# The offset convolution of the last image's units on rows stacked by DMA

**Trace summary.** The page is one execution under the profiler, slowest core; times in us unless marked ns, Lnnn a source line. Parts: engine busy times, 40 slices in busy tenths (PEclk is TensorE's granted clock), DMA queues, the critical chain, the costliest instruction groups (busy, mean ns, idle before and its releaser), DMA issues.

```text
span 6810.3 us, 154383 instructions
## 1 busy us (share of the span) xinstructions
PE 4694.4 (69%) x62060; PEld 2603.1 (38%) x62061; DVE 4301.5 (63%) x5672; ACT 2602.5 (38%) x4591; POOL 4391.9 (64%) x4258
## 2 busy tenths in 40 slices
PE   2344368887888788878887888788888888882100
PEld 2232234444444444444444444444444444442000
DVE  3545467777777777777777777777777773442221
ACT  1111134444444444444444444444444443441001
POOL 2777777777777777777777777777777760000530
PEclk8555579997999799978997998789989987886555
DMA  3122122212221222122212221212221110004127
GB/s 106 28 56 59 33 58 61 63 37 62 60 60 40 64 59 60 41 65 54 60 45 65 54 60 45 65 48 60 51 52 36 36 33 24 6 7 165 53 64 225
DMA packets 339324, 394.85 MB, mean 58 GB/s; under 512 B 78296, under 2 KB 213848, under 8 KB 337240
## 3 DMA queue, kind: packets, MB, share of 16 engines
q1 hardware_dynamic: 202968, 241.20, 11.8%
q0 software_dynamic: 135680, 143.93, 9.3%
HBM read 231.15 MB, written 152.11 MB: 56 GB/s over the span
## 4 chain that ended last, share of the span: by engine, by line
PE 39%; POOL 17%; DVE 16%; issue 10%; DVEq 6%; DMA 5%; ACT 5%; PEldq 1%; SPq 1%; ACTq 0%; PEld 0%; POOLq 0%
POOL big L561 15%; PE ps L1395 11%; PE ps L1406 7%; PE ps L1415 5%; PE ps L1429 4%; PE ps L1302 3%; PE ps L1333 2%; POOL big L582 2%; DVEq L993 2%; ACT big L711 2%; PE ps L1381 2%; DVE big L1020 2%; ACT big L692 2%; DVE big L992 2%; DVE big L986 1%
## 5 line engine op out<-in xcount | busy, mean ns | idle before, releaser
L561 POOL DMA_INDIRECT big<-kv_table,big x4096 | 4242.1, 1036 | 1354.2 <-issue 1244.0
L1395 PE MATMUL ps<-big,cst 32*64 32x256 f32 x18432 | 968.6, 430 | 294.7 <-ACT big L692 137.0
L1020 DVE TENSOR_TENSOR big<-big,ps 128x512 f32<-128x512 f32 x1152 | 722.9, 683 | 663.8 <-PE ps L1395 660.1
L692 ACT ACTIVATE big<-ps 128x512 f32<-128x512 f32 x1152 | 605.1, 597 | 1083.6 <-PE ps L1395 1079.9
L1395 PEld LDWEIGHTS ps<-big,cst 32*64 32x64 f32 x18432 | 515.3, 146 | 868.0 <-issue 812.6
L1406 PE MATMUL ps<-big,wgt 128*128 128x512 f32 x1152 | 719.2, 715 | 1.6 <-issue 1.6
L644 ACT ACTIVATE big<-big 128x1024 f32<-128x1024 f32 x256 | 270.6, 1057 | 909.0 <-DVE big L986 908.9
L1415 PE MATMUL ps<-big,wgt 128*128 128x512 f32 x1152 | 539.9, 616 | 31.8 <-DVE gm L862 22.3
L956 DVE TENSOR_TENSOR big<-big 128x1024 f32<-128x1024 f32 x256 | 314.0, 1227 | 349.8 <-DMA big<-kv_table,big 329.9
L1429 PE MATMUL ps<-big 64*32 64x144 f32 x16384 | 400.0, 332 | 119.5 <-DVE big L1029 70.1
L1343 PE MATMUL ps<-cst,big 128*128 128x128 f32 x2048 | 327.0, 312 | 217.4 <-ACT big L644 217.2
(11 more groups left out here) (151 smaller groups left out, 6503.8 us busy)
## 6 DMA issues: line engine op xcount, KB each, us to landing
kv_table<-big SPq DMA_DIRECT2D x64, 1024.0 KB, 6.7
big<-kv_table,big POOLq DMA_INDIRECT x4096
big<-x SPq DMA_DIRECT2D x128, 256.0 KB
xn_dram<-big SPq DMA_DIRECT2D x8, 2112.0 KB
y_dram<-big SPq DMA_DIRECT2D x65, 256.0 KB, 2.0
x_dram<-big SPq DMA_DIRECT2D x64, 256.0 KB
big<-y_dram SPq DMA_DIRECT2D x32, 512.0 KB, 4.2
big<-x_dram SPq DMA_DIRECT2D x32, 512.0 KB, 5.5
```

The source lines that it names most:

```text
L561: pool.indirect_dma_start(gat[:, n % GB, s, :], None, kv_entries[m % 2], bass.IndirectOffsetOnAxis(ap=idx[:, j * NS + s:j * NS + s + 1], a ...
L692: act.activation(wide[:, r], ps[:, bank["wide", e * KG + r], :], ACT.Copy).then_inc(wide_ev, 1)
L1020: dve.tensor_tensor(samp.rearrange("p (b m k) s -> p m b k s", b=NB, m=KG)[:, r, b:b + 2, k], wide[:, r].rearrange("p (b s) -> p b s", b=2 ...
L1395: ins = pe.matmul(ps[a * 64:(a + 1) * 64, bank[name, e * KG + r], b * NQ * PP:(b + 1) * NQ * PP] .rearrange("p (q s) -> p q s", s=PP), c(n ...
```

**Starting point.**

| what | before |
|---|---|
| time, median of 3 runs | 6813.91 us (6810.95 to 6815.48) |
| profiled execution: its time, its span | 6812.08 us, 6810.3 us |
| TensorE (PE) busy | 4694.4 us, 69% of the span |
| VectorE (DVE) busy | 4301.5 us, 63% |
| ScalarE (ACT) busy | 2602.5 us, 38% |
| GpSimd (POOL) busy | 4391.9 us, 64% |
| 5800 to 5850 us (last image): PE, DVE, ACT busy | 44.27, 20.63, 20.62 us of 50 |
| the same 50 us: granted TensorE clock, DMA | 0.93 of full speed, 7 GB/s |

**Reference program.**

```python
x = x + attention(_gn(x))      # 8x8 windows, keys and values bilinearly sampled at learned positions
x = x + conv(_gn(x))           # deformable 3x3 convolution, then batch norm and ReLU

def _deform_conv(x, w_off, b_off, w, b):
    off = conv3x3(x, w_off) + b_off            # 32 channels -> 27: 9 taps x (dy, dx) and 9 masks
    o1, o2, m = jnp.split(off, 3, axis=1)
    ...                                        # positions, four bilinear corners, times sigmoid(m)
    out = jnp.einsum('bckhw,ock->bohw', val * mask, w)
    return out + b
```

**Modification.** For m = 8, quads 1 to 7, the nine taps are replaced by twelve products: for each of three kernel columns `kx` and four strips, 96 rows (three kernel rows of 32 channels) by 32 output columns, over 512 columns, written to 32 partitions of the same bank. Their input `stk`, two buffers, holds a unit's rows three times, shifted by one row, and is filled by three DMA loads a unit from the normalised image `xn_dram`, which gets a zero row above and below each image. The weights `wo3` are loaded once. The products stand in steps 1 to 3 where the nine taps stood in steps 1 to 5.

```diff
-        xn_dram = nc.dram_tensor("xn_dram", (B, C, H * PADW), F32).ap()
+        xn_dram = nc.dram_tensor("xn_dram", (B, C, (H + 2) * PADW), F32).ap()
...
+        stk = [part("gat")[:, 0:NB * TS * PADW],
+               big[:, at["ks"][0]:at["ks"][0] + NB * TS * PADW]]
+        wo3 = part("w4")[:, 0:3 * CO]
...
+            def rows_of(m, i):
+
+                for ky in range(3):
+                    sp.dma_start(stk[i % 2][ky * C:(ky + 1) * C],
+                                 bass.AP(xn_dram.tensor, xn_dram[m, 0, (i * TS + ky) * PADW:].offset,
+                                         [[(H + 2) * PADW, C], [SR * PADW, NB], [1, TS * PADW]])).then_inc(rows_in[i % 2], 16)
...
+                    if m == B:
+                        sp.wait_ge(o_out, B * NWS)
+                        sp.dma_start(wo3[0:3 * C], far_const[0:3 * C, 0:3 * CO]).then_inc(s_const, 16)
+                        sp.wait_ge(xn_stored, 16 * m)
+                        sp.wait_ge(s_const, 48)
+                        rows_of(m - 1, 1)
+                        rows_of(m - 1, 2)
                     if unit:
                         y_out(m - 2, NU - 1, n)
...
+                if m == B and q + 2 < NU:
+                    sp.wait_ge(cof_mm, n + 2)
+                    rows_of(m - 1, q + 2)
...
             load(0)
+            sp.wait_ge(zero_ready, 1)
+            for g in range(G):
+                for row in (0, H + 1):
+                    sp.dma_start(xn_g[g, :, row * PADW:(row + 1) * PADW], pad[:, 0]).then_inc(edges_stored, 16)
...
+                def offset_taps(kx):
+
+                    for s in range(NB):
+                        ins = pe.matmul(ps[s * CO:(s + 1) * CO, ACC, :].rearrange("p (t r q) -> p t r q", r=TS, q=TS),
+                                        wo3[0:3 * C, kx * CO:(kx + 1) * CO],
+                                        stk[q % 2][0:3 * C].rearrange("p (s r w) -> p s r w", s=NB, r=TS)
+                                        [:, s, :, kx + 1:kx + 1 + W].rearrange("p r (t q) -> p t r q", q=TS),
+                                        start=(kx == 0), stop=(kx == 2))
+                    if kx == 2:
+                        ins.then_inc(cof_mm, 1)
...
-                taps = {1: 0, 2: 2, 3: 4, 4: 6, 5: 8}
+                taps = {} if m == B else {1: 0, 2: 2, 3: 4, 4: 6, 5: 8}
...
+                        if m == B and not edge and 1 <= k <= 3:
+                            if k == 1:
+                                pe.wait_ge(rows_in[q % 2], 48 * ((q + 1) // 2))
+                                pe.sem_inc(pe_turn, 1)
+                            offset_taps(k - 1)
```

More of the change, by code:

```diff
@@ L68 @@
          "xw": NWS // 2 * 8, "yw": 2 * NWS // 2 * 8, "hb": 2}
-FAR = {"ones": P, "strip": NB, "pxk": K2, "pyr": TS * K2, "urow": NUF, "wcv": 3 * C}
+FAR = {"wo3": 3 * CO, "ones": P, "strip": NB, "pxk": K2, "pyr": TS * K2, "urow": NUF, "wcv": 3 * C}
 WEIGHT = {"wq": 2 * 2 * C, "wkv": NB * HEADS * KV, "kvb": NB * HEADS * KV, "wos": NB * 4 * HEADS, "osb": 4 * HEADS, "qb": 2,
@@ L130, in program @@
         xn_g = xn_dram.rearrange("(g b) c e -> g (b c) e", g=G)
+        xn_rows = slice(PADW, (H + 1) * PADW)
         st_g = st_dram.rearrange("(g b) c s k -> g (b c) (s k)", g=G)
@@ L253, in program @@
         pad_in, halo_in, xn_stored = sem("pad_in"), sem("halo_in"), sem("xn_stored")
+        edges_stored, rows_in = sem("edges_stored"), [sem("rows_in0"), sem("rows_in1")]
         cof_mm, off_ev, pos_ready = sem("cof_mm"), sem("off_ev"), sem("pos_ready")
@@ L441, in quad @@
                         sp.wait_ge(pad_in, m)
+                        if m == 1:
+                            sp.wait_ge(edges_stored, 64)
                         sp.dma_start(pad[C:P, 0:2, 2:W + 2], pad[0:3 * C, SR:SR + 2, 2:W + 2]).then_inc(halo_in, 16)
@@ L447, in quad @@
                     if rows:
-                        sp.dma_start(strips(xn_dram[m - 1]),
+                        sp.dma_start(strips(xn_dram[m - 1, :, xn_rows]),
                                      pad[:, 2:SR + 2].rearrange("p r q -> p (r q)")).then_inc(xn_stored, 16)
@@ L486, in _ @@
             sp.wait_ge(st_stored, 16 * B)
-            sp.wait_ge(s_const, 48)
+            sp.wait_ge(s_const, 64)
             meet(sp, "sp")
@@ L501, in load_pad @@
                 def load_pad():
-                    sp.dma_start(fpad[:, 2:H + 2].rearrange("p r q -> p (r q)"), xn_g[g]).then_inc(fpad_in[g], 16)
+                    sp.dma_start(fpad[:, 2:H + 2].rearrange("p r q -> p (r q)"), xn_g[g, :, xn_rows]).then_inc(fpad_in[g], 16)
                     sp.wait_ge(fpad_in[g], 16)
@@ L1679, in far_constants @@
     put("urow", np.broadcast_to(np.arange(NUF) * TS, (P, NUF)))
+    wo = np.zeros((3, C, 3, CO), np.float32)
+    wo[:, :, :, :NO] = a["L1_conv_w_off"].transpose(2, 1, 3, 0)
+    put("wo3", wo, 3 * C)
     put("wcv", a["L1_conv_w"].reshape(C, C, 3, 3).transpose(3, 1, 2, 0).reshape(3 * C, 3 * C), 3 * C)
```

**After the run.** New time over old: 0.9969, so close to no change.

The changed kernel takes 6790.16 us (median of 12 runs, 6765.89 to 6806.80) where the kernel before takes 6812.75 us (12 runs, 6799.31 to 6817.69): 22.6 us less, a ratio of 0.9969 with a 95% interval of 0.9960 to 0.9978. The profiled execution took 6790.17 us.

The account below looks back on a forecast made before the run. TensorE was taken to bound the sampling stage of seven units: 10.6 us of taps become 4.1 us, less 0.8 us given back, so 5.7 us a unit, 40 us for seven; 6814 - 40 = 6774 us, range 6754 to 6796 us.

Parts of the forecast that it names:

- the pace of the sampling stage: Last image, quads 1 to 7: TensorE sets it, with nine taps of 1.18 us, about 10.6 us a unit on the path.
- A group of four column-tiled products: Replacing taps in the sampling stage: about 1.36 us of TensorE each, three 4.1 us, relieving TensorE of 6.5 us a unit.
- the hand-overs: Between TensorE, ScalarE and VectorE, in steps losing all taps: about 2.5 us a step; two such steps give back 0.8 us.
- 5.7 us a unit: Gain left in each of quads 1 to 7 after 0.8 us of the 6.5 us is given back.
- The first load of rows: Stacked rows, loaded after the normalised image's store: only this load may come a few microseconds late; others a unit ahead.
- the sum, seven times 5.7 us: Whole forecast gain over the last image's seven units without attention: 40 us, from 6814 to 6774 us.
- The prediction's way to the other side: Slower case, sampling stage: spreads stay at 1.93 us, twelve cost 10.7 us a unit more; about 6871 us, chance 0.05.
- more gaps: Slower case's reason: TensorE, idling more often, stays at the pace of 1.93 us a spread and 2.01 us a tap.

**Why the prediction was right in direction and nearly twice too large.**

The main cause of the outcome: the change takes 6.2 us out of each unit in which TensorE keeps its full clock but for a few microseconds (52.0 to 45.8 us), but the column-tiled products that replace the full ones do not bring the clock back once it has fallen to half, and the longer time at half takes about half of the gain (21.8 of 43.4 us). The kernel became 22.6 us faster, from 6812.75 to 6790.16 us, where 40 us were forecast. (A tap is one full product of 128 x 128 of the offset convolution, a spread the 24 narrow instructions of TensorE that make sampling weights; a unit has nine taps before the change and twelve spreads.)

Point by point:

- TensorE was said to set the pace of the sampling stage, with nine taps of 1.18 us on the path. The trace after agrees: over the seven units the offset convolution fell from 84.7 to 33.7 us of TensorE, and the units got shorter with it.
- A group of four column-tiled products was put at 1.36 us, from narrow products elsewhere in the kernel. It took 1.09 to 1.19 us at the full clock: four narrow products cost what one full tap costs. The Trainium skill, "TensorE: Matmul & The Clock Gate", Part 3, says that products in different column tiles overlap in the array; this trace agrees, 8 instructions of 0.6 us and more in 1.09 us.
- In the steps left without taps, the hand-overs were to stretch a step to about 2.5 us. Measured: 2.62 us from one set of VectorE's products to the next.
- So 5.7 us a unit were forecast, and the short units, which lose little clock, gave 6.2 us.
- The first load of rows was feared to come a few microseconds late. It did not; the new products never wait.
- The step that failed is the sum, seven times 5.7 us: it took every unit to run at the same share of full clock as before. In the profiled execution four of seven units kept the half clock for about 40 us, in place of three with 14 to 20 us and one with 10 us before, and took 56.4 us, 10.6 over a short one; before, long ones were up to 7 us over. Worked out from the units' times: the excess over short units was 387.4 - 7 x 52.0 = 23.4 us before and 365.8 - 7 x 45.8 = 45.2 us after. The 21.8 us between the two are what is missing from 7 x 6.2 = 43.4 us, which leaves 21.6 us. That the 6790.16 us still lie within the stated 6754 to 6796 us is luck as far as the clock goes: the sum had no term for its loss.
- The prediction's way to the other side, TensorE staying at the pace of 1.93 us a spread, is what happened, in part of the units. Its reason, more gaps, was wrong: in stretch after stretch of 4 us TensorE was busy for 4.00 us and the clock stayed at 0.50. It was also priced too high: 8.2 us a unit over the units of before, where a long unit took 56.4 us, 4.4 us over a short one of before; a group of tiled products took 1.94 us at half.

That the clock is the cause, and that it depends on the kind of product, was shown by four runs. With four unused full products added to each unit in TensorE's waits and among the distance products, the changed kernel took 6742.1 us, 48 us less than without them, and the clock mostly stayed at its full level. The kernel before with the same additions took 6786.4 us: with the clock held in both, the change is worth 44 us by the medians (27 us in the seven units of the two traces, where the changed kernel still lost some clock; its two units without any loss took 44.4 and 44.7 us, six of the seven in the kernel before 50.4 to 51.0 us). With three full products of the same length in place of the twelve tiled ones, six taps left out and the row loads kept, the seven units took 333.8 us in place of 365.8 us, and the half clock ended after 14 us at most. With six full products added to the sampling steps, the units took 385.2 us, as before the change (387.4 us), and the kernel 6815.7 us. So neither the loads nor the hand-overs took the gain.

The Trainium skill, "TensorE: Matmul & The Clock Gate", Part 1, says that a monitor sets the clock by how busy TensorE has been of late. Where busy means having instructions in work, this trace disagrees: between 5808 and 5828 us TensorE was never idle, and 1.2 GHz is what it was granted. The measurement decides: in these runs it mattered which products made it busy.

Left open: which property of the products it is (the rows and columns they use, or how their instructions overlap), since only full ones were tried in place of the tiled ones. Not every narrow product leaves the clock low: in all four long units it came back in the sampled values, products of 64 x 32, ahead of the convolution's full ones. Nor do the runs show why some units have the clock back after 3 to 7 us and others do not. That the wider scatter after the change (6766 to 6807 us, against 6799 to 6818 us) is the number of long units in a run, at 10.6 us each, would fit, but was only argued: just one execution of each kernel was profiled.

**What to carry to other kernels.**

When full products are replaced by tiled ones, check the granted clock over stretches of a few microseconds around them, and not only the busy time saved: here the neighbours, unchanged, took 16.7 us longer. A product whose result nobody uses, put where TensorE waits anyway, can be worth more than the work it adds: four a unit gave 26 us in the kernel before and 48 us in the changed one. And price a change separately for units at either level of the clock, with how many there are of each.

**What the runs showed of the hardware.**

- In the long units of the changed kernel TensorE stayed at the half clock for 37 to 41 us. For 23.8 us of this, in one of them, it was busy without a gap on products of 32 x 64 and 96 x 32 alone, and the clock was 0.50. It rose during the sampled values, products of 64 x 32. With one full product of 128 x 128 in each of three steps in place of the 96 x 32 ones, it rose after 14 us at most.
- The fall comes behind some 5 us of distance products (32 x 96), with 8 short transposes and a wait after them: 1.00 in one stretch of 4 us with TensorE busy for all of it, 0.52 in the next with 2.73 us busy. With full products between and behind them, the stretch behind them kept 1.00 with 2.48 us busy.
